# Graph attention on one core: row normalisation moved to GpSimd, one more group of own flat masks on VectorE

## The diff under test

GpSimd subtracts the mean and multiplies by 1/sqrt(variance) for chunks 0 to 5, one instruction for each block of 128 rows, after it has made 1/sqrt(variance); VectorE still does so for the last chunk. Group 15 of the even passes 2 to 12 gets own flat masks, and in group 16 of these passes VectorE makes two of the four compares instead of one.

```diff
     def split(k, g):
-        return k >= 2 and g % 4 == 1
+        return k >= 2 and (g % 4 == 1 or k % 2 == 0 and g == 15)
@@ dve_share
-        return 1 if k % 2 == 0 and g == 16 else 2
+        return 2
@@ gpsimd, for c in range(1, NCH), after the loads of chunk c
                 inverse_std(c - 1, slice(0, BLOCKS[c - 1]))
+
+                pool.wait_ge(rstd_ready, c)
+                for j in range(BLOCKS[c - 1]):
+                    last = nc.gpsimd.tensor_scalar(x_res[:, j], x_res[:, j], mv[:, j, 0:1], rstd[:, j],
+                                                   ALU.subtract, ALU.mult)
+                last.then_inc(out_ready, 1)
@@ vector, finish_step
                 if g == 18:
                     dve.wait_ge(bn_done, c + 1)
                     block_means(js).then_inc(mv_ready, 1)
-                if g == 24:
-                    dve.wait_ge(rstd_ready, c + 1)
-                    normalise(slice(0, nb // 2))
-                if g == 26:
-                    normalise(slice(nb // 2, nb)).then_inc(out_ready, 1)
```

## The computation

```python
# x (8192, 128), adj (8192, 8192) of zeros and ones, 4 heads of 32 features
h_prime = (x @ weight.T).reshape(n, heads, f_out)
alpha_src = jnp.sum(h_prime * att_src, axis=-1)
alpha_dst = jnp.sum(h_prime * att_dst, axis=-1)
C = alpha_src[None, :, :] + alpha_dst[:, None, :]
tau = adj.T[..., None] * jnp.exp(jnp.maximum(0.2 * C, C))
att = tau / jnp.sum(tau, axis=1, keepdims=True)
z = jnp.einsum('mnh,nhf->mhf', adj.T[..., None] * att, h_prime).reshape(n, heads * f_out) + bias
y = x + z
out = (y - mean(y)) / sqrt(var(y) + 1e-5)        # per row
```

## Baseline

| | before |
|---|---|
| time, median of 3 runs | 1427.08 us (1426.48 to 1427.71) |
| the profiled execution | 1426.4 us, span 1424.6 us |
| TensorE busy | 1360.8 us (96%) |
| VectorE busy | 1362.9 us (96%) |
| ScalarE busy | 1367.5 us (96%) |
| GpSimd busy | 134.9 us (9%) |
| shares of the chain that ended last | TensorE 55%, ScalarE 38%, VectorE 4% |

### One profiled run, no edit

One profiled execution on the slowest core, in us unless ns is written; L12 is line 12 of the kernel. 1 busy time (PEld: TensorE's weight loads), 2 busy tenths in 40 slices (PEclk: granted clock), 3 DMA queues, 4 the chain that ended last, 5 costly groups with the idle time before them and its releaser, 6 DMA issues.

```text
span 1424.6 us, 59092 instructions
## 1 busy us (share of the span) xinstructions
PE 1360.8 (96%) x27550; PEld 1351.8 (95%) x27550; DVE 1362.9 (96%) x1700; ACT 1367.5 (96%) x1240; POOL 134.9 (9%) x136
## 2 busy tenths in 40 slices
PE   6877999999999999999999999999999999999996
PEld 5877999999989999999999999999999999999996
DVE  6999989999999999999999999999999999899997
ACT  4899999999999999999999999999999999999995
POOL 1100110200001100101000002000002000012000
PEclk9999999999999999999999999999999999999999
DMA  9994999458779358899268889278888276785200
GB/s 194 179 195 126 168 135 157 91 128 80 67 98 136 88 126 84 70 124 121 79 144 73 73 124 128 67 147 72 104 100 127 71 125 57 91 128 103 81 3 17
DMA packets 91069, 152.50 MB, mean 107 GB/s; under 512 B 3772, under 2 KB 78152, under 8 KB 90824
## 3 DMA queue, kind: packets, MB, share of 16 engines
q0 software_dynamic: 59136, 67.12, 53.4%
q1 hardware_dynamic: 31376, 80.75, 16.3%
q10 hardware_dynamic: 312, 0.86, 0.2%
HBM read 332.73 MB, written 17.31 MB: 246 GB/s over the span
## 4 chain that ended last, share of the span: by engine, by line
PE 55%; ACT 38%; DVE 4%; issue 2%; DMA 1%; SPq 0%; POOLq 0%; DVEq 0%; POOL 0%; ACTq 0%
ACT masks_raw L452 37%; PE psum L865 35%; PE psum L869 13%; PE psum L874 7%; DVE masks_raw L524 1%; DVE masks_raw L650 1%; ACT vals L429 1%; DVE flat L608 0%; DMA drow<-first_dst_scores_dram 0%; DMA vals<-in_xT_dram 0%; ACT stage L460 0%; PE psum L834 0%; DMA first_dst_scores_dram<-drow 0%; DVE x_res L713 0%; DVE stage L672 0%
## 5 line engine op out<-in xcount | busy, mean ns | idle before, releaser
L865 PE MATMUL psum<-vals,masks_raw 128*128 128x132 f16 (+1 forms) x16384 | 1337.2, 213 | 43.1 <-DVE masks_raw L650 29.9
L452 ACT ACTIVATE masks_raw<-drow,s_steep 128x1280 fp8e4<-128x1280 f32 (+2 forms) x1139 | 1327.1, 1260 | 27.4 <-DMA drow<-first_dst_scores_dram 17.9
L865 PEld LDWEIGHTS psum<-vals,masks_raw 128*128 128x128 fp8e4 x16384 | 1180.9, 96 | 49.9 <-issue 26.9
L869 PE MATMUL psum<-vals,adj 128*128 128x132 f16 x5376 | 960.6, 221 | 0.9 <-issue 0.9
L650 DVE TENSOR_TENSOR masks_raw<-masks_raw,adj 128x2560 uint16<-128x2560 uint16 (+2 forms) x448 | 612.6, 1368 | 9.6 <-issue 9.6
L524 DVE TENSOR_SCALAR masks_raw<-drow,s_neg 128x1280 fp8e4<-128x1280 f32 (+2 forms) x653 | 523.4, 827 | 15.1 <-PE psum L874 13.4
L869 PEld LDWEIGHTS psum<-vals,adj 128*128 128x128 fp8e4 x5376 | 517.5, 96 | 0.3 <-issue 0.3
L874 PE MATMUL psum<-vals,flat 128*128 128x66 f16 x3712 | 234.8, 192 | 1.7 <-issue 1.7
L874 PEld LDWEIGHTS psum<-vals,flat 128*128 128x128 fp8e4 x3712 | 225.2, 96 | 2.3 <-issue 2.2
L388 POOL DMA_DIRECT2D adj<-in_adj_dram x112 | 92.7, 829 | 1158.8 <-PE psum L874 902.4
L874 PE MATMUL psum<-vals,adj 128*128 128x66 f16 x1920 | 190.7, 192 | 0.0
(11 more groups left out here) (63 smaller groups left out, 142.4 us busy)
## 6 DMA issues: line engine op xcount, KB each, us to landing
adj<-in_adj_dram POOLq DMA_DIRECT2D x80, 640.0 KB, 11.0
vals<-vals_dram SPq DMA_DIRECT2D x48, 792.0 KB, 4.9
drow<-dst_scores_dram SPq DMA_DIRECT2D x10, 1280.0 KB, 11.0
vals_dram<-vals SPq DMA_DIRECT2D x16, 792.0 KB, 7.1
adj<-in_adj_dram POOLq DMA_DIRECT2D x16, 512.0 KB, 8.8
adj<-in_adj_dram POOLq DMA_DIRECT2D x16, 384.0 KB, 25.6
vals<-in_xT_dram SPq DMA_DIRECT2D x8, 512.0 KB, 7.3
x_res<-in_x_dram SPq DMA_DIRECT2D x5, 640.0 KB, 10.7
```

Source lines behind the costliest of these rows:

```text
L452: last = nc.scalar.activation(masks[:, i % RING, h, t, 0:width(k)], d[:, h], ACT.Sigmoid, scale=STEEP, bias=s_steep[:, n, hh:hh + 1], satu ...
L865: nc.tensor.matmul(psum[:, bank, o:o + w], masks[:, i % RING, h, t, js], vals[:, n, h, 0:w], start=n == 0 and o == 0, stop=False, skip_gro ...
L869: return nc.tensor.matmul(o, adj8[:, n, js], vals[:, n, :, VA:VT], start=False, stop=n == NT - 1, skip_group_check=True)
```

## Expected

It took TensorE, ScalarE and VectorE, all nearly out of slack, to bound a full pass. Six even passes gain about 5 us, less 1 to 2 us for GpSimd's friction, giving 1423.3 us, range 1418.5 to 1431.

## On the chip

Change in run time: -0.25%.

| | before | after |
|---|---|---|
| time, median of 8 runs each | 1426.88 us | 1423.14 us (1420.75 to 1425.74) |
| ratio, after to before | | 0.9975, 95% interval 0.9964 to 0.9985 |
| profiled execution, span | 1424.6 us | 1419.5 us |
| TensorE busy | 1360.8 us | 1356.2 us |
| ScalarE busy | 1367.5 us | 1360.4 us |

A forecast was written before the change was run, and what follows sets the result against it.

The forecast's parts named there:

- The sum: Over six even passes, one with six blocks to normalise and one with narrower masks: about 5 us gained without friction.
- Three engines are nearly out of slack: In a full pass of ten blocks, TensorE, ScalarE and VectorE; longest wait in the seventh pass is VectorE's 0.7 us.
- TensorE's 1.0 us: Saving in each of six even passes from one group turned to own masks, 2.5 us instead of 3.5 us.
- A pass shortens only if all three lose work: Full pass: TensorE, ScalarE and VectorE must all be relieved; per even pass 1.0, 1.26 and 0.4 us less.
- GpSimd's friction: GpSimd and busy VectorE disturb each other; GpSimd's 128-column operations may cost VectorE something, 1 to 2 us off the gain.
- VectorE's balance: Each even pass: ten normalisations off, 2.75 us; a compare of 0.86 and an XOR of 1.48 us on; 0.4 us less.
- The feared case: 56 moved operations each stop VectorE 0.34 us, 19 us; VectorE sets even passes, about 1438 us; slower by over 0.2%: 0.23.

## Afterwards

### Why the prediction was right on the time, and where its steps were off

The time before was 1426.88 us, the forecast 1423.3 us, the time after 1423.14 us.

**The main cause.** The change relieves ScalarE and TensorE, and moving the normalisation is what makes VectorE able to follow. Own masks and the compare without the move, with VectorE still normalising, made the kernel slower: 1433.1 us, 0.48% over the kernel before, with VectorE busy for 1374.5 us where it was 1362.9 us before. With the move added it is 1423.1 us. The move alone was worth next to nothing (1426.1 us, a ratio of 0.9993 with an interval that includes 1). So VectorE's relief is needed, and the gain itself is that of the other two engines.

**That the time came out so near is in part luck.** The sum had the six even passes, those in which a chunk is normalised, gain about 5 us, one of them with only six blocks. In the traces that one, the third pass, became 1.3 us longer instead (104.3 to 105.6 us; 104.3 us with the move and the compare alone, 104.9 us with the move and the own masks alone, and again 105.6 us with only one block of each chunk normalised, so GpSimd's work isn't the cause): with the added XOR and compare VectorE was late with the flat masks, for which TensorE waited 2.8 us there (0.7 before), and its relief comes only later in the pass. Six normalisations are also only 1.65 us off VectorE, against 2.34 us of added work. In two of the other even passes, of the gain of 1.2 us each only 0.2 and 0.4 us were left with the pass after it. What made up for this stays open. In the traced executions TensorE's clock has a share: before, it fell to 0.50 within two stretches of some 6 us in the working part, after, within one shorter one.

**"Three engines are nearly out of slack" held, for ScalarE most of all.** With the normalisation moved and the own masks in place, 83 compares on ScalarE per even pass (82 before, 81 with the change) gave 1432.3 us, to which a lower clock of TensorE after its waits added in the traced execution. In the seventh pass ScalarE was busy without a break with 81, 82 and 83 compares, and the pass took 102.9, 104.2 and 105.5 us: it sets that pass, where the sum had gone by TensorE, and the 1.22 us that the pass lost are one compare where the sum had TensorE's 1.0 us. The two are near each other, so for this pass the sum came out.

**"A pass shortens only if all three lose work" was too strict.** With VectorE and TensorE relieved but ScalarE not, the kernel took 1424.0 us (ratio 0.998, 0.9969 to 0.9991); with VectorE and ScalarE relieved but TensorE not, 1424.3 us (0.9978, 0.9965 to 0.9991). By the medians either gave most of the gain, where this step allowed next to none; both intervals still touch that of the move alone (0.9984 to 1.0002). In the seventh pass the step is right: 104.2 us with the move and TensorE lightened, as before, ScalarE filling it; 103.4 us with the move and ScalarE lightened, TensorE making up 99.7% of its chain; 102.9 us with both. But what a pass gains isn't what the kernel gains: in the traced execution with the move and TensorE lightened, four passes whose work is unchanged took 416.0 us against 419.5 us before, and with the whole change 418.6 us. Why these vary wasn't settled. The two reliefs overlap rather than add up; how the gain is divided between them is open, since the differences of under 1 us lie inside the intervals.

**GpSimd's friction was taken as 1 to 2 us, a size that no row gave; it was mis-sized in VectorE's balance.** The forecast had VectorE 0.4 us lighter per even pass before friction. Over the span its busy time rose by 1.8 us instead, from 1362.9 to 1364.7 us, where the counts alone (56 x 0.275 us off, 6 x 2.34 us on) would have it fall by 1.4 us: some 3 us of friction. Beside GpSimd the same four groups of VectorE's work took 12.08 us where they took 11.79 us without, some 0.08 us for each of GpSimd's operations and 56 x 0.08 = 4.5 us in all (an estimate). With 50 of the 56 operations left out VectorE was busy for 3.4 us less, and the kernel took 1420.6 us, 2.5 us less by the medians, with intervals that overlap. So VectorE lost some 3 to 4.5 us, and the price in the kernel's time was probably a little over the upper end.

**The feared case did not come.** It was that each moved operation stops VectorE for 0.34 us, which would have given about 1438 us. GpSimd took 3.1 us for an operation, yet VectorE lost 0.07 to 0.08 us for each. GpSimd had the time, since the ten operations of a chunk took 29 to 32 us and the trace shows no engine waiting for them. The Trainium skill, page "SBUF — State Buffer", section "Who interferes with whom", says that VectorE and GpSimd share a pair of ports, which VectorE uses in its two-port modes or for a second input in SBUF (the on-chip memory), and that whoever issues first holds the pair for the whole instruction while the other fully blocks. The trace agrees that the two disturb each other. That VectorE is shut out for a whole operation of GpSimd it does not bear out: no instruction of VectorE in the stretch was 3.1 us longer, the pair of compares went from 1.67 to 1.81 us, an XOR from 1.48 to 1.57 us, and the ANDs stayed at 1.47 to 1.48 us.

### What to carry to other kernels

Where several engines are balanced, an engine's relief shows its worth only together with the others': measure the parts alone and in pairs before one is called useless or the whole credited to one. A slow helper engine can be worth its price if its work has a late deadline, here 3.1 us on GpSimd for 0.275 us on VectorE, because what counts is the 0.08 us that it takes from the busy engine. What an engine is relieved of helps only from that point on: in the third pass VectorE's added work came in groups 15 and 16, its relief in groups 24 and 26, and the pass became 1.3 us longer. A gain read from one pass is not yet a gain of the kernel: the eleventh pass gained 1.2 us, and with the twelfth only 0.4 us were left.

### What was not expected of the hardware

A normalisation of 128 x 128 floats took GpSimd 3.1 us in the mean (2.2 to 6.1 us) beside a busy VectorE. Even with only one such operation per chunk it took 4.2 us in the median of six, so the length isn't caused by the normalisations following each other. What it takes beside an idle VectorE no run here shows.
